# TensorE's chunk loop with its back edge in front of a chunk's fifth group of heads instead of its first

**Profiler page.** How to read it: one execution, slowest core, us unless ns; L and a number is a source line. 1 busy time by engine, 2 the same in 40 slices (tenths; PEclk the granted TensorE clock), 3 DMA queues, 4 the chain that set the end, 5 groups by cost and what they waited for, 6 DMA issues and landing times.

```text
span 4641.1 us, 122269 instructions
## 1 busy us (share of the span) xinstructions
PE 4460.1 (96%) x42688; PEld 2830.2 (61%) x42688; DVE 3891.3 (84%) x6715; ACT 3168.5 (68%) x7496; POOL 1965.6 (42%) x1676
## 2 busy tenths in 40 slices
PE   1999999999999999999999999999999999999999
PEld 0566666666666666666666666666666666666665
DVE  6788888888888888888888888888888888888886
ACT  3677667666776777676767676766767666767675
POOL 3444344433444444444444444434444334444344
PEclk9999999999999999999999999999999999999999
DMA  4233322333223333223333233332233332233321
GB/s 128 78 118 105 95 75 89 120 111 97 90 70 113 118 106 98 79 81 120 117 98 98 69 100 120 111 98 86 75 113 118 102 97 76 88 120 112 97 92 66
DMA packets 364020, 457.24 MB, mean 99 GB/s; under 512 B 15268, under 2 KB 277668, under 8 KB 362916
## 3 DMA queue, kind: packets, MB, share of 16 engines
q1 hardware_dynamic: 363622, 450.86, 30.6%
HBM read 413.05 MB, written 37.75 MB: 97 GB/s over the span
## 4 chain that ended last, share of the span: by engine, by line
PE 86%; DVE 8%; issue 4%; SPq 1%; DMA 0%; DVEq 0%; ACT 0%; POOL 0%; ACTq 0%
PE bank L1080 29%; PE bank L1108 11%; PE bank L1128 6%; PE bank L1136 6%; PE bank L1249 5%; PE bank L1242 5%; PE bank L1241 5%; PE bank L1228 5%; PE bank L1177 5%; PE bank L1143 3%; PE bank L1151 2%; DVE arena L815 1%; DVE ld L842 1%; DVE x_lo L805 1%; PE bank L1089 1%
## 5 line engine op out<-in xcount | busy, mean ns | idle before, releaser
L542 ACT ACTIVATE ld<-ld,gw 128x128 f32<-128x128 f32 x3072 | 935.7, 389 | 7.3 <-issue 4.1
L1080 PE MATMUL bank<-x_hi,w_hi 128*128 128x512 f16 x2304 | 878.0, 381 | 17.1 <-DVE x_lo L805 11.7
L1080 PE MATMUL bank<-x_lo,w_hi 128*128 128x512 f16 x2304 | 875.5, 380 | 0.0
L1080 PE MATMUL bank<-x_hi,w_lo 128*128 128x512 f16 x2304 | 875.4, 380 | 0.0
L484 POOL TENSOR_TENSOR state<-state,dec 128x256 f32<-128x256 f32 x256 | 162.1, 633 | 1378.9 <-PE bank L1136 1356.2
L842 DVE TENSOR_TENSOR ld<-bank,ld 128x512 f32<-128x512 f32 x768 | 492.3, 682 | 169.8 <-PE bank L1108 167.9
L1108 PE MATMUL bank<-arena 64*128 64x128 f32 x8192 | 595.5, 285 | 19.5 <-issue 19.3
L1108 PEld LDWEIGHTS bank<-arena 64*128 64x128 f32 x8192 | 498.0, 187 | 117.0 <-issue 84.7
L557 ACT ACTIVATE sig<-bank,scales 128x512 f32<-128x512 f32 x256 | 175.9, 687 | 533.2 <-PE bank L1080 533.2
L469 POOL TENSOR_SCALAR_AFFINE_SELECT ld<-ld 128x1024 f32<-128x1024 f32 x384 | 420.1, 1103 | 224.1 <-DMA ld<-cum_all 224.1
L491 POOL TENSOR_TENSOR res<-res,bout_bc 128x512 f32<-128x512 f32 x128 | 178.3, 1393 | 756.1 <-DMA res<-in_u_dram 756.1
(11 more groups left out here) (164 smaller groups left out, 8998.5 us busy)
## 6 DMA issues: line engine op xcount, KB each, us to landing
ld<-cum_all SPq DMA_DIRECT2D x384, 512.0 KB, 5.0
ecum<-ecum_all SPq DMA_DIRECT2D x256, 256.0 KB
arena<-cum_all SPq DMA_DIRECT2D x128, 512.0 KB, 4.5
xn<-in_u_dram SPq DMA_DIRECT2D x32, 1024.0 KB, 6.8
res<-in_u_dram SPq DMA_DIRECT2D x128, 256.0 KB, 3.2
out_dram<-res SPq DMA_DIRECT2D x128, 256.0 KB, 2.1
arena<-in_w_in_dram SPq DMA_DIRECT2D x4, 1216.0 KB, 9.0
wo<-in_w_out_dram SPq DMA_DIRECT2D x1, 2048.0 KB
```

The source lines that it names most:

```text
L542: e = nc.scalar.activation(v, v, ACT.Exp, bias=gw[:, 2 * i + b, h:h + 1])
L1080: m = mm(bank[:, :], w[:, k, c0:c0 + P], x[:, k, :], start=(k == 0 and i == 0), stop=(k == KD - 1 and i == 2))
```

**Timings so far.**

- time, median of 3 runs: 4645.53 us (4643.86 to 4654.0)
- profiled execution: 4642.94 us, span 4641.1 us
- PE busy (matmuls): 4460.1 us, 96% of the span
- PEld busy (weight loads): 2830.2 us, 61%
- DVE busy: 3891.3 us, 84%
- ACT busy: 3168.5 us, 68%
- POOL busy: 1965.6 us, 42%
- chain that ended last: PE 86%, DVE 8%, issue 4%
- instruction queue: 382 packets, 6.26 MB, 0.6% of the DMA engines' span
- granted TensorE clock: 0.996

**Reference program.**

```python
xn = layernorm(x)                                  # x: (4, 4096, 512)
z, x, B, C, dt, A, trap, angles = split(xn @ W_in.T)
B, C = rot(rms(B) + B_bias), rot(rms(C) + C_bias)  # per head, 64 states
def step(h, inp):                                  # over the 4096 tokens
    h = a_t * h + x_t[..., None] * gb_t
    y = einsum('bhpn,bhn->bhp', h, c_t) + D * x_t
ys = scan(step, 0, ...)
mixer = (ys * silu(z)) @ W_out.T
ffn = (einsum('btmh,mh->btm', relu(s[..., None] * W1 + b1), W2) + b2) @ Wout + bout
out = x + mixer + ffn
```

**Change tried.** TensorE's stream gets its own loop. Its body is now groups 5 to 8 of a chunk, the tail, and groups 1 to 4 of the next chunk; groups 1 to 4 of the first chunk stand ahead of the loop, groups 5 to 8 of the last one behind it. The order of TensorE's matmuls and waits is the same, and the back edge is taken 31 times as before. The other engines' streams are as they were.

```diff
-            def main(it, pre):
+            def main(it, pre, groups):
                 n = it + 1
-                for g in range(NG):
+                for g in groups:
                     products(it, 2 * g + 1)
...
-            loop(pe, main, tail)
+            early, late = range(NG // 2), range(NG // 2, NG)
+            tail(0, False, True)
+            main(1, False, early)
+            if n_iter > 1:
+                with nc.Fori(1, n_iter, engines=bass.OrderedEngineSet([pe.engine]), hint_back_edge=True) as it:
+                    main(it, True, late)
+                    tail(it, True, True)
+                    main(it + 1, True, early)
+            main(n_iter, False, late)
+            tail(n_iter, True, False)
```

**After the run.** The kernel now needs 0.6% less time.

The changed kernel takes 4620.28 us (median of 5 runs, 4618.04 to 4622.19) against 4645.53 us (median of 5 runs, 4640.71 to 4654.0). The ratio is 0.994, 95% interval 0.9927 to 0.9953: faster by 25 us. The range of the prediction began at 4626 us, and its likeliest case lay on the other side.

The account below looks back on a forecast made before the run. The prediction took TensorE to bound the kernel where the change acts. From 9 to 20 us more for the moved jump it took the low half, 4645.5 + 10.5 = 4656 us, range 4626 to 4684 us.

Parts of the forecast that it names:

- likeliest case: Whole kernel: slower by over 0.2%, chance 0.41, against 0.29 for within 0.2% and 0.30 for faster by over 0.2%.
- The jump shows 0.6 us on average, and nothing behind the new place absorbs a pause: TensorE before score products: 19.3 us lost over 31 jumps; at the sixth group a later TensorE delays VectorE and the chunk.
- Less queued work covers the jump at the new place: Ahead of the moved jump: queued matmuls take 0.13 us each, not 0.21, so 0.3 or 0.65 us less is covered.
- So 0.9 to 1.25 us show at the new place, 31 times: TensorE's moved jump: 0.6 us saved at the old place, 0.9 to 1.25 us appearing instead, 9 to 20 us more overall.
- Strongest way to the other side: Chunk's start: transfers there cause the pause, so moving the jump saves 19 us, 4626 us; faster by over 0.2%, chance 0.30.

**Why the prediction was wrong.**

The main cause of the measured 25 us is where the jump lies in the fetched code, not where it stands in the work. Code is moved in packets of 16 KB, blocks of 256 instructions; the slot of the jump in its block decides how early the fetch of the block that is jumped to begins. In the kernel before, the packet with that block started 0.3 to 2.9 us after the jump had begun, in the changed kernel the last packet ahead of the jump started 5.3 to 5.9 us before it. With the jump left at its old place and only the code shifted, so that the jump lay at slot 164 of a 256-instruction block, the kernel took 4620.91 us, the same as the changed kernel's 4620.28; its jumps lasted 0.36 us in place of 3.8, as in the changed kernel. With the code of the changed kernel shifted so that its jump lay at slot 20, it took 4728.53 us. The change gained because it lengthened the code ahead of the loop, by 1165 instructions.

- *The jump shows 0.6 us on average, and nothing behind the new place absorbs a pause.* Right. The pauses were 19.5 us in the kernel before and 0.0 after, and they account for most of the 24.9 us of span. Up to 2.1 us of lost overlap and up to 3.4 us from two stretches at half the granted clock, which the sum had at nothing, can make the rest. That nothing absorbs a pause at the new place is seen with the jump put at slot 20 there: 80 us of pauses, and a time 108 us above the changed kernel's.
- *Less queued work covers the jump at the new place.* Right in kind, and undersized. Of a jump of 4.20 us at the old place 0.89 us showed, so 3.3 us were covered; of one of 3.35 us at the new place (jump at slot 20) 2.46 us showed, so 0.9 us were covered. The loss is 2.4 us for each jump, where I had 0.3 to 0.65 us: I took four or eight matmuls for queued, and in the kernel before up to 17 began during one jump.
- *So 0.9 to 1.25 us show at the new place, 31 times.* This is the step that failed: none showed there, and the jump is taken 30 times. The step took the jump's length for a constant that the change moves along. The length is the wait for a 16 KB block of code, 2.9 to 5.3 us in the kernel before, where the fetch starts late, and it falls to 0.36 us when the fetch is done before the jump. The change itself altered that by shifting the code. The records of the jump stood in the trace of the kernel before and weren't read; I inferred the cost from the pause behind it. Even they would have told only that a jump lasted 3.8 us, not on which slot the loop would come to lie.
- *Strongest way to the other side: the transfers at a chunk's start slow the fetch of code, and away from them 19 us are saved.* Near in time (4626 us), but by luck, for it is not the cause: the old place, transfers included, gives 4620.91 us once the jump lies far enough into its block. The transfers seem to have a part only when the fetch starts late; no run changed them, and this is read from the traces: with the jump at slot 36 at the old place the time stayed at 4645.04 us, with jumps of up to 5.3 us, while at the new place slot 52 cut the jumps from 3.5 to 2.4 us and the time from 4728.53 to 4670.72 us.

Open stays the slot at which the jump lay in the kernel before, and so in the changed one. With the jump put at slot 4 the kernel took 4646.92 us and at slot 36 4645.04 us (one run), with the kernel before beside them at 4645.87 and 4640.99 us. The earliest packet started 0.99 us after its jump at slot 4, 0.27 us after it in the kernel before and 0.70 us ahead of it at slot 36, which would put the kernel before in between. By my estimate from the instruction counts the jump of the changed kernel lies 146 slots further on (1165 of code and 5 of a longer body, less four blocks of 256), that is between 150 and 182 if this holds.

**What to carry to other kernels.**

In a loop whose body is many blocks of code long, read the jump's own duration in the trace (here 3.8 us in the middle), not only the pause behind it: queued work hid 3.3 of 4.2 us in one jump. The branch hint at the loop's head has to stay (without it the changed kernel took 4730.9 us), and the jump wants a long stretch of its own block ahead of it; here 164 instructions were enough at the old place, while 4 and 36 there and 20 and 52 at the new place were not. Any edit that changes the length of the code ahead of a loop, or in it, moves this slot, so a difference of half a per cent (25 us here) may be the slot's and not the edit's: compare with the slot held fixed.

**What I had not expected of the hardware.**

- The same jump costs 0.36 us at slot 164 of its block and 3.3 to 5.3 us at slot 4, in two kernels that differ in nothing else.
- The length of the jump is also what scattered the chunks of the kernel before: those behind the first took 140.5 to 143.5 us from one chunk's first score product to the next chunk's. With the fetch done early every one takes 140.53 us. The kernel's runs scattered less, too, from 4618.04 to 4622.19 us where the kernel before lay from 4640.71 to 4654.0 us (4630.16 to 4652.84 us beside the experiments); that the jumps alone did this isn't shown, since one run of each was profiled.
- Pauses of 1.6 to 3.0 us in a TensorE that is otherwise busy were followed at times by 3.4 to 6.8 us at half the granted clock (0.50, the lower of its two levels, 1.2 GHz). With pauses of about 2.7 us in each chunk (80 us in all) the mean granted clock was 0.990 in place of 0.996, and the time rose by 108 us.
